# Two-layer cross-attention: short TensorE operands padded to 128, and the four value chunks of a head group issued in one burst

**Profile.** The page is one execution under the profiler, slowest core; times in us unless marked ns, Lnnn a source line. Parts: engine busy times, 40 slices in busy tenths (PEclk is TensorE's granted clock), DMA queues, the critical chain, the costliest instruction groups (busy, mean ns, idle before and its releaser), DMA issues.

```text
span 905.5 us, 22182 instructions
## 1 busy us (share of the span) xinstructions
PE 848.1 (94%) x6032; PEld 419.3 (46%) x6072; DVE 629.3 (69%) x1579; ACT 544.0 (60%) x1114; POOL 328.5 (36%) x805
## 2 busy tenths in 40 slices
PE   5999999779999988999799999999999999999996
PEld 3666666424454544445354545444434434344342
DVE  4444554478878877787678788767777777777770
ACT  1444443336766655676566666667676676766764
POOL 1333333234445343554445445523222322323221
PEclk9999999869999999999999999999999999999998
DMA  8899999953333323333433323233232222322200
GB/s 232 299 307 291 292 311 342 308 185 103 94 103 113 114 62 114 107 96 105 114 119 92 121 75 83 59 100 96 68 82 76 72 76 63 89 73 76 77 15 25
DMA packets 99193, 118.34 MB, mean 131 GB/s; under 512 B 8476, under 2 KB 79772, under 8 KB 99100
## 3 DMA queue, kind: packets, MB, share of 16 engines
q1 hardware_dynamic: 99124, 117.60, 43.1%
HBM read 61.57 MB, written 52.06 MB: 125 GB/s over the span
## 4 chain that ended last, share of the span: by engine, by line
PE 68%; issue 14%; DMA 7%; POOL 4%; DVE 2%; ACT 2%; SPq 1%; POOLq 0%; DVEq 0%; ACTq 0%
PE by_key L730 18%; PE pv_bank L748 17%; PE by_query L697 14%; PE by_key L735 8%; DMA qs<-mrow 7%; POOL probs L473 4%; PE misc L787 3%; PE pv_bank L758 2%; PE by_key L765 2%; PE misc L806 1%; ACT mrow L940 1%; PE misc L805 1%; PE misc L778 1%; DVE fused L1055 1%; DMA k_stack<-probs 1%
## 5 line engine op out<-in xcount | busy, mean ns | idle before, releaser
L927 ACT ACTIVATE probs<-by_key 128x512 f32<-128x512 f32 x440 | 252.5, 590 | 57.1 <-PE by_key L730 41.9
L730 PE MATMUL by_key<-qs,ks 120*128 120x256 bf16 x1280 | 241.0, 276 | 30.3 <-DMA qs<-mrow 23.4
L697 PE MATMUL by_query<-ks,qs 96*128 96x512 bf16 x640 | 215.0, 387 | 6.3 <-DVE mx L1055 6.1
L748 PE MATMUL pv_bank<-probs,vtile 128*32 128x256 f32 x2560 | 198.7, 390 | 1.4 <-ACT probs L927 0.9
L730 PEld LDWEIGHTS by_key<-qs,ks 120*128 120x128 bf16 x1280 | 96.3, 98 | 204.3 <-issue 49.9
L927 ACT ACTIVATE probs<-probs 128x512 f32<-128x512 f32 x200 | 116.7, 621 | 92.0 <-DVE probs L1084 92.0
L1058 DVE TENSOR_REDUCE mx<-by_query 128x2 f32<-128x870 f32 x160 | 168.9, 1055 | 0.0
L1047 DVE TENSOR_REDUCE mx<-by_query 128x2 f32<-128x154 f32 x320 | 101.0, 316 | 87.9 <-PE by_query L697 75.8
L516 POOL TENSOR_TENSOR weighed<-weighed,mask_sb 128x64 f32<-128x64 f32 x80 | 23.4, 292 | 336.0 <-DVE weighed L1068 336.0
L473 POOL TENSOR_TENSOR probs<-probs 128x512 bf16<-128x512 f32 x48 | 55.4, 1155 | 124.5 <-DVE probs L1017 124.5
L748 PEld LDWEIGHTS pv_bank<-probs,vtile 128*32 128x32 f32 x2560 | 62.0, 108 | 79.6 <-issue 72.9
(11 more groups left out here) (112 smaller groups left out, 1012.2 us busy)
## 6 DMA issues: line engine op xcount, KB each, us to landing
ks<-k_stack SPq DMA_DIRECT2D x80, 288.0 KB
k_stack<-probs SPq DMA_DIRECT2D x48, 384.0 KB, 4.7
qs<-q_stack SPq DMA_DIRECT2D x80, 144.0 KB
sem_k_dram<-probs SPq DMA_DIRECT2D x16, 384.0 KB, 4.2
k_stack<-probs SPq DMA_DIRECT2D x48, 96.0 KB, 3.5
q_stack<-probs SPq DMA_DIRECT2D x24, 192.0 KB, 2.2
q_stack<-q_parts SPq DMA_DIRECT2D x24, 192.0 KB, 2.1
sem_k_dram<-probs SPq DMA_DIRECT2D x8, 512.0 KB, 4.9
```

Source lines behind the costliest of these rows:

```text
L697: mm = pe.matmul(by_query_bank[j % 2][:, t, :], qs[0:MROW, g, j, t * P:(t + 1) * P], ks[0:MROW, g, j, :], start=True, stop=True)
L730: mm = pe.matmul(o[:, c * S:(c + 1) * S], ks[0:KROWS, g, j, k * P:(k + 1) * P], qs[0:KROWS, g, j, :], start=(not here or c == 0), stop=not ...
L748: mm = pe.matmul(pv_bank[VW * j:VW * (j + 1), 0:S], vtile[:, g, c, j, :], probs[:, (HG * g + j) % RING, c * S:(c + 1) * S], start=(c == 0) ...
L927: act.activation(place, src, ACT.Exp, scale=SCALE).then_inc(probs_ready.sem, 1)
```

**Starting point.**

| | before |
|---|---|
| median of 3 runs | 906.32 us |
| span of the profiled execution | 905.5 us |
| PE (TensorE matmul) busy | 848.1 us, 94% |
| DVE (VectorE) busy | 629.3 us, 69% |
| ACT (ScalarE) busy | 544.0 us, 60% |
| POOL (GpSimd) busy | 328.5 us, 36% |
| PE in the chain of waits that ended last | 68% of the span |
| idle of PE ahead of by-key scores, until the `mrow` DMA | 23.4 us in all |

**Reference program.**

```python
q = x @ Wq;  k_text = text @ Wk;  k_ip = ip @ Wk_ip          # v likewise
text_out = softmax(q_h @ k_text_h.T * scale) @ v_text_h       # per head
sem      = (softmax(q @ k_text.T * scale) @ text) @ ip.T * scale
fused    = q_h @ k_ip_h.T * scale + 0.5 * sem                 # layer 1: without sem
ip_out   = softmax(fused) * mask @ v_ip_h                     # layer 1: without mask
out      = (text_out + ip_out) @ Wout + bout + x              # x of layer 1 is out of layer 0
```

**Modification.** Every operand of 32 rows or columns, and the 24 columns of `mpart`, is widened to 128. The added rows and columns hold zeros, or data whose product lands in places that nothing reads; `wq` and `wo` come zero-padded from the host, and six small memsets clear the tails. All four chunks of `times_values` are issued in one step, step 10 of the next group in layer 0 and step 6 in layer 1, and in layer 1 the turning and the weighing of the values move to steps 14 and 15.

```diff
-PE_TURN_O, PE_TURN_VALUES, PE_Q1 = ((4, 7), (15, 12), 15)
-PE_PV = ((3, 7, 10, 11), (3, 4, 7, 9))
+PE_TURN_O, PE_TURN_VALUES, PE_Q1 = ((4, 7), (15, 14), 15)
+PE_PV = ((10, 10, 10, 10), (6, 6, 6, 6))
-DVE_WEIGH, DVE_FINISH, DVE_REST = ((15, 10), 1, 15)
+DVE_WEIGH, DVE_FINISH, DVE_REST = ((15, 15), 1, 15)
...
-        mpart = sb("mpart", [P, QT, 2, PARTS, HG], BF16)
+        mpart_wide = sb("mpart", [P, MR + P], BF16)
-        o_sb = sb("o_sb", [P, QT, NG, HG, D])
+        o_wide = sb("o_sb", [P, QT * C + P - CT])
-        y_sb = sb("y_sb", [P, QT, C])
+        y_wide = sb("y_sb", [P, QT * C + P - CT])
...
-                const(wq_sb[0:CT, layer, 1, :], wq[layer, P:C, :])
+                const(wq_sb[:, layer, 1, :], wq[layer, P:2 * P, :])
...
-                    mm = pe.matmul(o[:, m, :], wq_sb[0:CT, 0, 1, m * P:(m + 1) * P], x_sb[0:CT, 1, :],
+                    mm = pe.matmul(o[:, m, :], wq_sb[:, 0, 1, m * P:(m + 1) * P], x_sb[:, 1, :],
...
-                    mm = pe.matmul(o[:, t * T:(t + 1) * T], qt32[0:CT, 1, t * P:(t + 1) * P],
-                                   kt32[0:CT, 1, :], start=False, stop=True)
+                    mm = pe.matmul(o[:, t * T:(t + 1) * T], qt32[:, 1, t * P:(t + 1) * P],
+                                   kt32[:, 1, :], start=False, stop=True)
...
-                    mm = pe.transpose(turned_max[:, t * P:(t + 1) * P],
-                                      mpart[:, t, :, :, :].rearrange("p a b c -> p (a b c)"), id_b[:, :])
+                    mm = pe.transpose(turned_max[:, t * P:(t + 1) * P], mpart_wide[:, t * MR:t * MR + P], id_b[:, :])
...
-                        mm = pe.transpose(misc[0:c1 - c0, m * S + t * P:m * S + (t + 1) * P],
-                                          o_sb[:, t, :, :, :].rearrange("p g h d -> p (g h d)")[:, c0:c1], id_f[:, :])
+                        mm = pe.transpose(misc[:, m * S + t * P:m * S + (t + 1) * P],
+                                          o_wide[:, t * C + m * P:t * C + (m + 1) * P], id_f[:, :])
...
-                        mm = pe.matmul(misc[:, t * C:(t + 1) * C], oT[0:rows, m, t * P:(t + 1) * P],
-                                       wo_sb[0:rows, layer, m, :], start=(m == 0), stop=(m == 1))
+                        mm = pe.matmul(misc[:, t * C:(t + 1) * C], oT[:, m, t * P:(t + 1) * P],
+                                       wo_sb[:, layer, m, :], start=(m == 0), stop=(m == 1))
...
-                    mm = pe.matmul(o, wq_sb[0:CT, 1, 1, m * P:(m + 1) * P], yT[0:CT, 1, :],
+                    mm = pe.matmul(o, wq_sb[:, 1, 1, m * P:(m + 1) * P], yT[:, 1, :],
...
+            for slot in x_slot:
+                dve.memset(slot[:, 1, :], 0.0).then_inc(x_zeroed, 1)
+            dve.memset(oT[:, 1, :], 0.0).then_inc(tails_zeroed, 1)
+            dve.memset(o_wide[:, QT * C:], 0.0).then_inc(tails_zeroed, 1)
+            dve.memset(y_wide[:, QT * C:], 0.0).then_inc(tails_zeroed, 1)
+            dve.memset(mpart_wide[:, QT * MR:], 0.0).then_inc(tails_zeroed, 1)
```

More of the change, by code:

```diff
@@ L133, in build @@
         res = sb("res", [P, QT, C])
-        y_sb = sb("y_sb", [P, QT, C])
+        y_wide = sb("y_sb", [P, QT * C + P - CT])
         q_parts = sb("q_parts", [P, PARTS, 2 * S], BF16)
         q_rest = sb("q_rest", [P, 2 * S])
+        mpart = mpart_wide[:, 0:QT * MR].rearrange("p (t a b c) -> p t a b c", t=QT, a=2, b=PARTS)
+        o_sb = o_wide[:, 0:QT * C].rearrange("p (t g h d) -> p t g h d", t=QT, g=NG, h=HG)
+        y_sb = y_wide[:, 0:QT * C].rearrange("p (t c) -> p t c", t=QT)
         UNITS = ["k0", "krem", "q", "k1", "s0", "s1"]
@@ L171, in build @@
                  by_query_bank[1][:, 1, :], by_key_bank[0][:, :], by_key_bank[1][:, :], pv_bank[:, :], misc[:, :]]
-        turned_max = by_key_bank[0][0:MR, 0:S // 2].bitcast(BF16)
+        turned_max = by_key_bank[0][:, 0:S // 2].bitcast(BF16)
         turned = pv_bank[:, S:2 * S].rearrange("p (a r) -> p a r", r=VW)
@@ L182, in build @@
         gram_zeroed = sem("gram_zeroed")
+        x_zeroed = sem("x_zeroed")
+        tails_zeroed = sem("tails_zeroed")
         pool_init = sem("pool_init")
@@ L296, in _, with load_batch @@
                 s.start(sp)
-            def load_batch(b, slot):
+            def load_batch(b, slot, first=False):
                 sp.dma_start(ctx_slot[slot][:, 0, :], ctxT[b, 0:P, :]).then_inc(ctx_in[slot].sem, 16)
                 sp.dma_start(ctx_slot[slot][:, 1, :], ctxT[b, P:CD, :]).then_inc(ctx_in[slot].sem, 16)
+                if first:
+                    sp.wait_ge(x_zeroed, LAYERS)
                 sp.dma_start(x_slot[slot][:, 0, :], xT[b, 0:P, :]).then_inc(x_in[slot].sem, 16)
@@ L309, in _ @@
             const(wki, wk_ip.rearrange("(a p) c -> p a c", p=P), keys_in)
-            load_batch(0, 0)
+            load_batch(0, 0, True)
             for layer in range(LAYERS):
                 const(wq_sb[:, layer, 0, :], wq[layer, 0:P, :])
-                const(wq_sb[0:CT, layer, 1, :], wq[layer, P:C, :])
+                const(wq_sb[:, layer, 1, :], wq[layer, P:2 * P, :])
             const(wvt, wv_text.rearrange("(a p) c -> p a c", p=P))
@@ L319, in _ @@
                 const(wo_sb[:, layer, 0, :], wo[layer, 0:P, :])
-                const(wo_sb[0:CT, layer, 1, :], wo[layer, P:C, :])
+                const(wo_sb[:, layer, 1, :], wo[layer, P:2 * P, :])
             const(bo_sb[:, :, :], bo)
@@ L686, in _ @@
             pe.wait_ge(zeroed, 2)
+            pe.wait_ge(tails_zeroed, 4)
             pe.wait_ge(kinds_in, (1 + NG) * 16)
@@ L775, in turn_o @@
                     pe.wait_ge(q1_rest.sem, q1_rest.at(n - 1, 1))
-                for m, (c0, c1) in enumerate(((0, P), (P, C))):
+                for m in range(2):
                     for t in range(QT):
-                        mm = pe.transpose(misc[0:c1 - c0, m * S + t * P:m * S + (t + 1) * P],
-                                          o_sb[:, t, :, :, :].rearrange("p g h d -> p (g h d)")[:, c0:c1], id_f[:, :])
+                        mm = pe.transpose(misc[:, m * S + t * P:m * S + (t + 1) * P],
+                                          o_wide[:, t * C + m * P:t * C + (m + 1) * P], id_f[:, :])
                 mm.then_inc(o_turned.sem, 1)
@@ L785, in project_out @@
                 for t in range(QT):
-                    for m, rows in enumerate((P, CT)):
-                        mm = pe.matmul(misc[:, t * C:(t + 1) * C], oT[0:rows, m, t * P:(t + 1) * P],
-                                       wo_sb[0:rows, layer, m, :], start=(m == 0), stop=(m == 1))
+                    for m in range(2):
+                        mm = pe.matmul(misc[:, t * C:(t + 1) * C], oT[:, m, t * P:(t + 1) * P],
+                                       wo_sb[:, layer, m, :], start=(m == 0), stop=(m == 1))
                 mm.then_inc(y_mm.sem, 1)
@@ L793, in turn_y @@
                 pe.wait_ge(y_ready.sem, y_ready.at(n, 1))
-                for m, (c0, c1) in enumerate(((0, P), (P, C))):
+                for m in range(2):
                     for t in range(QT):
-                        mm = pe.transpose(misc[0:c1 - c0, m * S + t * P:m * S + (t + 1) * P], y_sb[:, t, c0:c1],
-                                          id_f[:, :])
+                        mm = pe.transpose(misc[:, m * S + t * P:m * S + (t + 1) * P],
+                                          y_wide[:, t * C + m * P:t * C + (m + 1) * P], id_f[:, :])
                 mm.then_inc(y_turned.sem, 1)
@@ L888, in _ @@
                 act.wait_ge(products.sem, products.at(b, pe_job["krem"]))
-                copy("k32", kt32[0:CT, 1, :], bank_of("krem")[0:CT, 0:T])
+                copy("k32", kt32[:, 1, :], bank_of("krem")[:, 0:T])
                 high_part(1)
@@ L939, in take_m_rows @@
                 act.wait_ge(m_row_in.sem, m_row_in.at(n, g))
-                act.activation(mrow[:, :], turned_max, ACT.Copy).then_inc(m_row_out.sem, 1)
+                act.activation(mrow[:, :], turned_max[0:MR, :], ACT.Copy).then_inc(m_row_out.sem, 1)
             def copy_pv(n, g):
@@ L1152, in side_by_side @@
         return np.concatenate([w0[:, :P], w1[:, :P], w0[:, P:], w1[:, P:], pad], axis=1)
-    wq = np.zeros((LAYERS, C, 2 * P), f)
-    wq[0, :, :C] = dims_first(L0_xattn_Wq)
-    wq[1, :, :C] = dims_first(np.asarray(L1_xattn_Wq).T)
+    wq = np.zeros((LAYERS, 2 * P, 2 * P), f)
+    wq[0, :C, :C] = dims_first(L0_xattn_Wq)
+    wq[1, :C, :C] = dims_first(np.asarray(L1_xattn_Wq).T)
+    wo = np.zeros((LAYERS, 2 * P, C), f)
+    wo[0, :C] = np.asarray(L0_xattn_Wout)
+    wo[1, :C] = np.asarray(L1_xattn_Wo).T
     kind = np.zeros((2, PARTS, HG, NG, HG, L), f)
@@ L1177 @@
         "wq": wq,
-        "wo": np.stack([np.asarray(L0_xattn_Wout), np.asarray(L1_xattn_Wo).T]),
+        "wo": wo,
         "bo": np.tile(np.stack([np.asarray(L0_xattn_bout), np.asarray(L1_xattn_bo)]), (P, 1, 1)),
```

**Effect.** Slower: a run takes 5.6% more time than it did.

The changed kernel takes 955.73 us (median of 4 runs, 955.41 to 956.28) against 906.54 us for the kernel before beside it: a ratio of 1.056, with a 95% interval of 1.0528 to 1.0593. It is slower by 49 us. In the profiled executions the span grew from 905.5 to 954.5 us.

| from the start of one turning of values to another | before | after |
|---|---|---|
| start of the program to the 1st | 209.2 us | 207.3 us |
| 1st to 40th (layer 0) | 388.1 us | 390.5 us |
| 40th to 80th (layer 1) | 298.6 us | 348.0 us |
| 80th to the end | 9.6 us | 8.7 us |

A forecast was written before the change was run, and what follows sets the result against it. The prediction took TensorE to bound both attention layers until VectorE binds. Savings of 34 us in layer 1 and 30 us in layer 0, with 1 us in the first stage, gave 906 - 64 = 842 us, range 818 to 874.

The forecast's parts named there:

- The prices of the switches: TensorE in both layers: each merge of value chunks saves 0.15 us, perhaps 0.25 with the entry into the burst.
- a further chunk in a burst: Value chunks on TensorE: a lone chunk lasts 0.64 us, two back to back 1.13 us, so a second adds 0.49 us.
- the output projection: TensorE, 8 records of 160 columns alternating 128 and 32 rows: from 1.83 to 1.2 us, 0.6 us an item saved.
- The step that failed: Both attention layers: TensorE, busy 259.03 of 260 us in layer 1, bounds them, so its savings reach the end until VectorE binds.
- Layer 1: Second attention layer: about 0.85 us saved in each of 40 groups, 34 us, with three merges a group (0.45 to 0.75 us).
- Layer 0: First attention layer: about 1.1 us a group, cut to 0.75 us by VectorE's share and its starving at mid group; 30 us.
- TensorE bounds layer 0: First attention layer: TensorE is busy 182.15 of 200 us against VectorE's 154.10, so TensorE sets the time.
- The wait for the maxima's DMA: Layer 0: the whole burst stands behind the turned maxima, so this 0.77 us wait is mostly covered.
- The way to a slower time that was named: A 2 us burst leaves VectorE idle and ScalarE without by-key scores: 0.3 us a group, ending at 930 us; slower 0.04.
- The first stage: Start of the kernel, held by DMA: 1 us gained, less small memsets and larger loads.

**Why the prediction was wrong.**

**The main cause.** The forecast was 842 us (818 to 874); the kernel took 955.7 us. All of the loss is in layer 1, which went from 298.6 to 348.0 us. There the new steps put all four value chunks directly behind the transpose of the next group's maxima, where two of them had stood ahead of it, and the weighing of the values behind the last maxima. On GpSimd the splitting of the maxima stands behind the joining, which waits for that weighing, and the transpose waits for the splitting. TensorE so stopped 1.34 to 1.73 us ahead of the transpose in 29 of the 40 groups, and in the layer all stops there came to 44.2 us. Behind some of them the burst ran at half the granted clock: 12 bursts of layer 1 took up to 3.6 us in place of 1.93 us, 18.3 us in all. In the trace's account TensorE's idle time in layer 1 rose by 52.7 us (from 3.0 to 55.7), the slow bursts added 18.3 us, and the rest of its work fell by 21.7 us (from 295.6 to 273.9 us): 49.3 us more. The experiments show the cause: with the steps of layer 1 alone put back the kernel took 891.2 us, 64.5 us less than the changed kernel; with nothing but the splitting put ahead of the joining on GpSimd it took 903.95 us, 51.8 us less, and no burst was slow. The padding is innocent: alone it made the kernel 20.5 us faster (883.9 us), and the new steps without it took 978.9 us.

**The prices of the switches were right.** The forecast said that a further chunk in a burst adds 0.49 us, not 0.64 us, and that the output projection would fall from 1.83 to 1.2 us. A burst of four took 1.93 us, 0.43 us for each further chunk, and the projection 1.25 us. The Trainium skill, "TensorEngine Tiling (Array Packing)", section Key Properties, says that changing the tiling mode drains TensorE. The trace fits that, though it does not show a drain as such: the same eight records of 160 columns took 0.58 us less once they no longer alternated between 128 and 32 rows. So TensorE's work did fall; it was the way from there to the end that was wrong.

**The step that failed** is "what TensorE saves there reaches the end until VectorE binds". It took busy shares of layer 1 (TensorE 259 of 260 us, VectorE 194, ScalarE 180) for room, and put the waits that the new order makes at nothing. Shares tell how much work an engine has, not when it may start it. Layer 1 was forecast 34 us faster by 0.85 us a group. TensorE's work there fell by 21.7 us, and the layer became 49.4 us slower by 52.7 us of new waits and 18.3 us of slow bursts, with VectorE no busier than before (210 us against 213). The forecast priced the diff's lines for TensorE and left out the one that moves the weighing.

**Layer 0** was forecast 30 us faster and became 2.4 us slower. The forecast did see that the long burst starves VectorE, and took 0.35 us a group off for it, of 1.1 us. In an ordinary group of 9.08 us VectorE worked 7.49 us and stood 1.48 us behind the burst. With layer 1's steps put back, spreading the chunks of layer 0 again left the ordinary group at 9.08 us and made the kernel 7.3 us faster (883.9 against 891.2 us). So the merge saved nothing there and cost some 7 us; the padding took 6.3 us off layer 0. That TensorE bounds layer 0, as the forecast began, does not hold for its ordinary groups: they took 9.0 to 9.1 us with and without padding, merged or spread. What does hold them there stays open.

**The wait for the maxima's DMA** was forecast to be covered, and it was: TensorE's idle time until it fell from 23.4 to 5.3 us. In the ordinary group VectorE's wait behind the burst came in its place (1.48 us, against 0.27 and 0.93 us with the chunks spread), so the time did not move.

**The way to a slower time that was named** was a burst that starves VectorE and ScalarE, 0.3 us a group, ending at 930 us, with 4% for any slower time. The starving is real: with the burst moved ahead of the transpose, and the weighing back, ScalarE stood 1.59 us behind the burst, layer 1 took 15.1 us (0.38 us a group) more than with spread chunks, and the kernel 909.3 us. The size is near the named one by chance, since that was meant against the kernel before, net of every saving. The ring of waits through the weighing, the joining and the splitting, and the clock behind it, were not in it, and they made most of the loss: 51.8 us of the 64.5 us that the new steps of layer 1 cost went with the order of two GpSimd pieces.

**The first stage** was forecast 1 us faster; the 1st turning of values, which ends it and the first group, came 1.9 us earlier.

**What to carry to other kernels.**

Before merging or moving work on the busiest engine, follow for each buffer it writes the ring of waits that leads back to it through the other engines, and ask what each of them is given in front of the piece that closes it; the order of two short GpSimd pieces was worth 52 us here. A burst that is cheaper for its own engine is also a stretch in which the others get nothing (VectorE stood 1.48 us and ScalarE 1.59 us behind it): spread chunks, at higher cost each, beat every merged burst that was run. Split a diff with two ideas: the padding alone was 20.5 us faster, and the schedule hid it.

**What the runs showed of the hardware that was not expected.**

The granted clock of TensorE fell to half behind a stop of under 2 us. In one group of layer 1 it was 1.00 in the 1.5 us in which the engine stood nearly all the time, 0.50 in the 0.8 us when work resumed, 0.56 in the burst, and 1.00 behind it. 12 of the 40 groups had such a burst; in the kernels whose waits ahead of the transpose were shorter (at most 0.6 us with the splitting first, at most 1.1 us with the weighing back) the clock of layer 1 was 1.00 throughout. The Trainium skill, "TensorE: Matmul & The Clock Gate", Part 1, says that a hardware monitor halves the clock by how busy the array has been lately. The trace agrees with the two levels, 1.00 and 0.50. Why one stop is followed by the low clock and the next, of like length, is not, stays open.

One thing in layer 0 also stays open. Twice in the layer, in all the kernels with padding, a group took 16 to 18 us; with the new steps and no padding the two took 14.0 and 14.7 us, and in the kernel before, the three longest took 11.7 to 12.9 us. In one of them in the changed kernel VectorE stood 3.29 us with nothing that the profile shows as its releaser, and TensorE 4.47 us until VectorE was done. They fall near where the loop over pairs of items returns to its start; no run isolated it.
